# Eight-row tiles in two slots for a row-scaling kernel: initial * (X @ alphas) + X + bias

## The chip, the core and the metric

One Trainium2 chip; the program runs on one of its cores. The metric is the device time in microseconds. Three runs of the kernel before gave 946.18 to 946.55 us, with a median of 946.48.

## The reference

Everything is float32. `initial` and `X` are 16384 x 2048 (134.2 MB each), `alphas` is 2048 x 1, `bias` has 2048 elements:

```
scale = X @ alphas                      # one number per row
return initial * scale + X + bias
```

So each row of X is reduced to a dot product with alphas, that number scales the same row of initial, and X and the bias are added.

## The kernel before

Three engines do the work. SyncE (SP) issues the large transfers, all from one queue, in one written order. TensorE runs once, at the start: with a row of ones it copies alphas and then the bias to all 128 partitions, into two PSUM tensors, `alphas_all` and `bias_all` (L146, L150). ScalarE only issues the two small loads for that (L226, L227). VectorE does all the arithmetic.

A tile has 512 rows of the matrices: `ROWS` = 4 rows for each of 128 partitions, so that a partition's four rows are one unbroken run of 32 KB in HBM (`tile_of`, L74). A tile of one matrix is 4 MB, and there are 32 tiles. In SBUF there are `SLOTS` = 3 slots for X (`x_tiles`) and 3 for initial (`init_tiles`). The result is written over initial in its slot and stored from there.

VectorE does three things for each of the four rows in a partition, each over 128 x 2048 elements: `dot` (L159) multiplies the row of X by alphas and sums it into `scales`, `shift` (L165) adds the bias to X in place, and the mix (L180, in `mixes`) computes initial * scale + X into the initial slot. Its order is one tile ahead: the dots and shifts of tile n+1 come before the mixes of tile n. The first tile's dots all come before its shifts, since the bias arrives in PSUM later.

SP's order in its loop (L109 to L114) is, for each tile n in slot s: wait until the mixes of n are done, store n, load X of tile n+3 into the slot, wait until the store of n has landed (`stored[s]`), load initial of tile n+3. In the last tiles the order changes (L116 to L136): initial of tiles 30 and 31 is loaded late, and the last tile's initial and result move in five pieces (three single rows and two half rows), each with its own wait, as does `mix_last` (L186). The initial load of tile 2 waits for the bias to be spread (L105), since alphas and bias are staged in that slot.

VectorE waits for `x_loaded[s]` ahead of a tile's dots and for `init_loaded[s]` ahead of its mixes. DMA issues on SP do not block on the transfer; only the `wait_ge` lines do.

Of the kernel before, what the change touches and what calls it, by code (L numbers as in the profile page):

```python
# [7 lines left out]
PARTITIONS = 128  # L8
ROWS = 4
SLOTS = 3  # L10
BANK = 512
SPRAY = 16
PAD = 4
DMA_DONE = 16


def rec_scale_program(nc, initial, X, alphas, bias, out):
# [4 lines left out]

    B, D = X.shape
    TILE_ROWS = PARTITIONS * ROWS
    TILES = B // TILE_ROWS
    BANKS = D // BANK
    PREV, LAST = TILES - 2, TILES - 1
    PREV_SLOT, LAST_SLOT = PREV % SLOTS, LAST % SLOTS
    assert B % TILE_ROWS == 0 and D % BANK == 0 and D % SPRAY == 0
    assert 2 * BANKS <= 8  # L30


    PIECES = [(r, 0, D) for r in range(ROWS - 1)] + [(ROWS - 1, 0, D // 2), (ROWS - 1, D // 2, D // 2)]

    with ExitStack() as ctx:  # L35
        def sbuf(name, shape):
            return ctx.enter_context(nc.sbuf_tensor(name, shape, F32))

        def sem(name):
            return ctx.enter_context(nc.semaphore(name))  # L40

        x_tiles = sbuf("x_tiles", [PARTITIONS, SLOTS, ROWS, D])
        init_tiles = sbuf("init_tiles", [PARTITIONS, SLOTS, ROWS, D])
        products = sbuf("products", [PARTITIONS, D])
        scales = sbuf("scales", [PARTITIONS, SLOTS, ROWS])
        ones = sbuf("ones", [1, PARTITIONS])
        alphas_all = ctx.enter_context(nc.psum_tensor("alphas_all", [PARTITIONS, D], F32))
        bias_all = ctx.enter_context(nc.psum_tensor("bias_all", [PARTITIONS, D], F32))
# [15 lines left out]
        x_loaded = [sem(f"x_loaded{s}") for s in range(SLOTS)]  # L64
        init_loaded = [sem(f"init_loaded{s}") for s in range(SLOTS)]
        last_init_loaded = [sem(f"last_init_loaded{i}") for i in range(len(PIECES))]
        stored = [sem(f"stored{s}") for s in range(SLOTS)]
        last_stored = sem("last_stored")
        dots_done = sem("dots_done")
        shifts_done = sem("shifts_done")  # L70
        mixes_done = sem("mixes_done")
        last_mixes_done = sem("last_mixes_done")

        def tile_of(dram, n):  # L74
            return dram[bass.ds(n * TILE_ROWS, TILE_ROWS), :].rearrange("(p r) d -> p r d", p=PARTITIONS)

# [6 lines left out]
        @block.sync  # L83
        def _(sp):


            def load_x(n, s):
                sp.dma_start(x_tiles[:, s], tile_of(X, n)).then_inc(x_loaded[s], DMA_DONE)

            def load_init(n, s):  # L90
                sp.dma_start(init_tiles[:, s], tile_of(initial, n)).then_inc(init_loaded[s], DMA_DONE)

            def store(k, n, s):

                sp.wait_ge(mixes_done, k * (SLOTS * ROWS) + (s + 1) * ROWS)
                sp.dma_start(tile_of(out, n), init_tiles[:, s]).then_inc(stored[s], DMA_DONE)

            load_x(0, 0)
            load_init(0, 0)
            load_x(1, 1)  # L100
            for s in range(2, SLOTS):
                load_x(s, s)
                load_init(s - 1, s - 1)

            sp.wait_ge(bias_spread, BANKS)  # L105
            load_init(SLOTS - 1, SLOTS - 1)

            LOADS = PREV // SLOTS
            with sp.Fori(0, LOADS - 1) as k:  # L109
                for s in range(SLOTS):  # L110
                    store(k, k * SLOTS + s, s)
                    load_x(k * SLOTS + (s + SLOTS), s)
                    sp.wait_ge(stored[s], k * DMA_DONE + DMA_DONE)
                    load_init(k * SLOTS + (s + SLOTS), s)  # L114

            for n in range((LOADS - 1) * SLOTS, PREV):  # L116
                s, after = n % SLOTS, n + SLOTS
                store(n // SLOTS, n, s)
                if after < TILES:
                    load_x(after, s)  # L120
                if after < PREV:
                    sp.wait_ge(stored[s], len(range(s, after, SLOTS)) * DMA_DONE)
                    load_init(after, s)
                if after == LAST:

                    sp.wait_ge(stored[PREV_SLOT], PREV // SLOTS * DMA_DONE)
                    load_init(PREV, PREV_SLOT)
                    sp.wait_ge(stored[LAST_SLOT], LAST // SLOTS * DMA_DONE)
                    for i, (r, c, w) in enumerate(PIECES):
                        sp.dma_start(init_tiles[:, LAST_SLOT, r, c:c + w],  # L130
                                     tile_of(initial, LAST)[:, r, c:c + w]).then_inc(last_init_loaded[i], DMA_DONE)
            store(PREV // SLOTS, PREV, PREV_SLOT)
            for i, (r, c, w) in enumerate(PIECES):
                sp.wait_ge(last_mixes_done, i + 1)
                sp.dma_start(tile_of(out, LAST)[:, r, c:c + w],
                             init_tiles[:, LAST_SLOT, r, c:c + w]).then_inc(last_stored, DMA_DONE)  # L136
            for s in range(SLOTS):
                sp.wait_ge(stored[s], len(range(s, LAST, SLOTS)) * DMA_DONE)
            sp.wait_ge(last_stored, len(PIECES) * DMA_DONE)

# [12 lines left out]
        @block.vector  # L153
        def _(dve):
            def dot(n, s, r):
                if not isinstance(n, int) or n or r:

                    dve.wait_ge(dots_done, n * ROWS + r)
                nc.vector.tensor_tensor_reduce(  # L159
                    out=products[:], in0=x_tiles[:, s, r], in1=alphas_all[:], scale=1.0,  # L160
                    scalar=0.0, op0=ALU.mult, op1=ALU.add,
                    accum_out=scales[:, s, r:r + 1]).then_inc(dots_done, 1)

            def shift(s, r):
                nc.vector.tensor_tensor(x_tiles[:, s, r], x_tiles[:, s, r], bias_all[:],  # L165
                                        ALU.add).then_inc(shifts_done, 1)

            def dots_and_shifts(k, s):

                dve.wait_ge(x_loaded[s], k * DMA_DONE + DMA_DONE)  # L170
                for r in range(ROWS):
                    dot(k * SLOTS + s, s, r)
                    shift(s, r)

            def mixes(k, s):
                dve.wait_ge(dots_done, (k * SLOTS + s) * ROWS + ROWS)
                dve.wait_ge(shifts_done, (k * SLOTS + s) * ROWS + ROWS)
                dve.wait_ge(init_loaded[s], k * DMA_DONE + DMA_DONE)
                for r in range(ROWS):
                    nc.vector.scalar_tensor_tensor(  # L180
                        out=init_tiles[:, s, r], in0=init_tiles[:, s, r],
                        scalar=scales[:, s, r:r + 1], in1=x_tiles[:, s, r],
                        op0=ALU.mult, op1=ALU.add).then_inc(mixes_done, 1)

            def mix_last():
                dve.wait_ge(dots_done, TILES * ROWS)  # L186
                dve.wait_ge(shifts_done, TILES * ROWS)
                for i, (r, c, w) in enumerate(PIECES):
                    dve.wait_ge(last_init_loaded[i], DMA_DONE)
                    nc.vector.scalar_tensor_tensor(  # L190
                        out=init_tiles[:, LAST_SLOT, r, c:c + w], in0=init_tiles[:, LAST_SLOT, r, c:c + w],
                        scalar=scales[:, LAST_SLOT, r:r + 1], in1=x_tiles[:, LAST_SLOT, r, c:c + w],
                        op0=ALU.mult, op1=ALU.add).then_inc(last_mixes_done, 1)

            nc.vector.memset(ones[:], 1.0).then_inc(ones_ready, 1)  # L195

            dve.wait_ge(alphas_spread, BANKS)
            dve.wait_ge(x_loaded[0], DMA_DONE)
            for r in range(ROWS):
                dot(0, 0, r)  # L200
            dve.wait_ge(bias_spread, BANKS)
            for r in range(ROWS):
                shift(0, r)
            mixes(0, 0)
            dots_and_shifts(0, 1)
            PERIODS = PREV // SLOTS
            with dve.Fori(0, PERIODS) as k:

                for s in range(1, SLOTS - 1):
                    dots_and_shifts(k, s + 1)  # L210
                    mixes(k, s)
                dots_and_shifts(k + 1, 0)
                mixes(k, SLOTS - 1)
                dots_and_shifts(k + 1, 1)
                mixes(k + 1, 0)
            for n in range(PERIODS * SLOTS + 1, LAST):
                dots_and_shifts((n + 1) // SLOTS, (n + 1) % SLOTS)
                mixes(n // SLOTS, n % SLOTS)
            mix_last()

        @block.scalar
# [6 lines left out]

# [26 lines left out]
```

## Time and profile before

| | us |
|---|---|
| Median of three runs | 946.48 |
| Profiled execution, device time | 946.8 |
| Profiled execution, span | 945.0 |
| VectorE busy in the span | 856.7 (91%) |
| SP's DMA queue, share of 16 engines | 99.2% |
| Moved | 402.68 MB, mean 426 GB/s |

The span runs from the first to the last recorded event of one profiled execution; the device time of that execution is 1.8 us longer. VectorE's busy time counts its instructions alone. The share of a DMA queue is the time that its packets took, over the time of all 16 DMA engines; a packet is one contiguous run on one partition, or one engine's completion signal (under 512 bytes).

### The profile page before, as it was taken

What the parts mean: (1) busy time and instruction counts of PE and PEld (TensorE: products, weight loads), DVE (VectorE), ACT (ScalarE), POOL (GpSimd) and SP (SyncE); (2) the same over time, 40 slices, a digit from 0 to 9 for tenths busy, and PEclk for the clock granted to TensorE, in tenths of its full rate; (3) what the DMA queues carried; (4) which work ended last, traced back from release to release, by engine and by line L of the source; (5) the groups of instructions that cost most, each with busy time, mean ns of one, the idle gap of its engine ahead of it and who ended that gap; (6) DMA issues with size and microseconds to landing.
All of it is one profiled execution on the core that took longest, in us unless ns stands there. A gap on an engine that the chain in (4) does not pass through costs nothing. (4 is left out here: it accounts for less than half of the span.)

```text
span 945.0 us, 1102 instructions
## 1 busy us (share of the span) xinstructions
PE 14.0 (1%) x16; PEld 5.1 (1%) x16; DVE 856.7 (91%) x514; POOL 0.2 (0%) x4
## 2 busy tenths in 40 slices
PE   5000000000000000000000000000000000000000
PEld 2000000000000000000000000000000000000000
DVE  3999999889899989989899988999898999999994
POOL 0000000000000000000000000000000000000000
DMA  9999999999999999999999999999999999998988
GB/s 400 422 422 440 424 440 426 437 427 440 427 437 429 436 430 436 430 434 430 436 430 437 429 437 427 437 430 437 427 438 426 440 427 438 426 438 387 423 355 355
DMA packets 15041, 402.68 MB, mean 426 GB/s; under 512 B 1696, under 2 KB 1728, under 8 KB 2240
## 3 DMA queue, kind: packets, MB, share of 16 engines
q1 hardware_dynamic: 14976, 402.66, 99.2%
q10 hardware_dynamic: 64, 0.02, 0.0%
q14 instruction: 1, 0.01, 0.0%
HBM read 268.45 MB, written 134.22 MB: 426 GB/s over the span
## 5 line engine op out<-in xcount | busy, mean ns | idle before, releaser
L159 DVE CUSTOM_DVE_ANT_0 products<-x_tiles,alphas_all 128x2048 f32<-128x2048 f32 x128 | 292.0, 2281 | 74.9 <-DMA x_tiles<-in_r_X_dram 60.4
L165 DVE TENSOR_TENSOR x_tiles<-x_tiles,bias_all 128x2048 f32<-128x2048 f32 x128 | 291.9, 2282 | 0.0
L180 DVE SCALAR_TENSOR_TENSOR init_tiles<-init_tiles,scales,x_tiles 128x2048 f32<-128x2048 f32 x124 | 283.1, 2345 | 0.1
L159 DVE DVE_READ_ACCUMULATOR2_ANT scales<- 128x1 f32 x128 | 10.5, 82 | 0.0
L190 DVE SCALAR_TENSOR_TENSOR init_tiles<-init_tiles,scales,x_tiles 128x2048 f32<-128x2048 f32 (+1 forms) x5 | 9.3, 1916 | 0.0
L146 PE MATMUL alphas_all<-init_tiles,ones 1*128 1x512 f32 x8 | 7.2, 1072 | 8.2 <-DMA init_tiles<-in_L_rec_alphas_dram 8.2
L150 PE MATMUL bias_all<-init_tiles,ones 1*128 1x512 f32 x8 | 7.0, 1056 | 0.0
L150 PEld LDWEIGHTS bias_all<-init_tiles,ones 1*128 1x128 f32 x8 | 2.7, 332 | 4.2 <-issue 4.2
L146 PEld LDWEIGHTS alphas_all<-init_tiles,ones 1*128 1x128 f32 x8 | 2.5, 325 | 11.3 <-issue 11.3
L195 DVE MEMSET ones<- 1x128 f32 x1 | 0.2, 165 | 0.8 <-PEq L242 0.8
L242 POOL MEMSET const-bfloat16-1.0<- 128x1 bf16 x1 | 0.1, 102 | 0.0
L242 POOL MEMSET const-uint8-127<- 128x1 uint8 x1 | 0.1, 102 | 0.0
L242 POOL MEMSET const-float32-0.0<- 128x1 f32 x1 | 0.1, 99 | 0.2 <-issue 0.2
L242 POOL MEMSET const-float32-1.0<- 128x1 f32 x1 | 0.1, 99 | 0.0
## 6 DMA issues: line engine op xcount, KB each, us to landing
x_tiles<-in_r_X_dram SPq DMA_DIRECT2D x32, 4096.0 KB, 30.6
init_tiles<-in_r_initial_dram SPq DMA_DIRECT2D x31, 4096.0 KB, 19.4
out_dram<-init_tiles SPq DMA_DIRECT2D x31, 4096.0 KB, 21.4
init_tiles<-in_r_initial_dram SPq DMA_DIRECT2D x3, 1024.0 KB, 24.1
out_dram<-init_tiles SPq DMA_DIRECT2D x3, 1024.0 KB, 11.6
init_tiles<-in_r_initial_dram SPq DMA_DIRECT2D x2, 512.0 KB, 27.4
out_dram<-init_tiles SPq DMA_DIRECT2D x2, 512.0 KB, 12.0
init_tiles<-in_L_rec_alphas_dram ACTq DMA_DIRECT2D x1, 8.0 KB, 7.3
```

The lines of the kernel that those rows point to most:

```text
L146: nc.tensor.matmul(alphas_all[:, b * BANK:(b + 1) * BANK], ones[:], bank_of_row(alphas_row, b), start=True, stop=True).then_inc(alphas_spr ...
L150: nc.tensor.matmul(bias_all[:, b * BANK:(b + 1) * BANK], ones[:], bank_of_row(bias_row, b), start=True, stop=True).then_inc(bias_spread, 1)
L159: nc.vector.tensor_tensor_reduce(out=products[:], in0=x_tiles[:, s, r], in1=alphas_all[:], scale=1.0, scalar=0.0, op0=ALU.mult, op1=ALU.ad ...
L165: nc.vector.tensor_tensor(x_tiles[:, s, r], x_tiles[:, s, r], bias_all[:], ALU.add).then_inc(shifts_done, 1)
L180: nc.vector.scalar_tensor_tensor(out=init_tiles[:, s, r], in0=init_tiles[:, s, r], scalar=scales[:, s, r:r + 1], in1=x_tiles[:, s, r], op0 ...
L190: nc.vector.scalar_tensor_tensor(out=init_tiles[:, LAST_SLOT, r, c:c + w], in0=init_tiles[:, LAST_SLOT, r, c:c + w], scalar=scales[:, LAST ...
L195: nc.vector.memset(ones[:], 1.0).then_inc(ones_ready, 1)
L242: nc = _bacc.Bacc("TRN2", target_bir_lowering=False, num_devices=1)
```

## The change

The tile becomes twice as tall: `ROWS` = `HALVES` x `HALF_ROWS` = 2 x 4 = 8 rows per partition, 16 tiles, and `SLOTS` = 2. Initial and the result move in transfers of 8 MB, with 64 KB per partition. X moves in halves of 4 MB: four of a partition's eight rows, so 32 KB out of each 64 KB, into one of two half buffers (`x_halves`). SBUF use is the same: two X halves instead of three X tiles, four halves' worth of initial in place of three tiles.

VectorE finishes each half before it begins the next: dots and shifts of a half, then its mixes. SP's order per tile n is now: wait for the mixes of the first half of tile n-1, load the first X half of n, wait until the store of tile n-2 has landed, load initial of n, wait for the mixes of the second half of n-1, load the second X half of n, store n-1. The last tile's result is stored in two halves, and no transfer is smaller than 4 MB.

```diff
-ROWS = 4
-SLOTS = 3
+HALF_ROWS = 4
+HALVES = 2
+SLOTS = 2
...
-        x_tiles = sbuf("x_tiles", [PARTITIONS, SLOTS, ROWS, D])
+        x_halves = sbuf("x_halves", [PARTITIONS, HALVES, HALF_ROWS, D])
...
+            def load_x(n, h):
+                sp.dma_start(x_halves[:, h], tile_of(X, n)[:, half(h)]).then_inc(x_loaded[h], DMA_DONE)
...
+            def wait_mixes(n, h):
+
+                sp.wait_ge(mixes_done, n * ROWS + (h + 1) * HALF_ROWS)
+
+            def store(n, s):
                 sp.dma_start(tile_of(out, n), init_tiles[:, s]).then_inc(stored[s], DMA_DONE)
 
             load_x(0, 0)
             load_init(0, 0)
+            load_x(0, 1)
+
+            sp.wait_ge(bias_spread, BANKS)
+            load_init(1, 1)
+            wait_mixes(0, 0)
+            load_x(1, 0)
+            wait_mixes(0, 1)
             load_x(1, 1)
...
+            store(0, 0)
+
+            with sp.Fori(1, PASSES) as k:
                 for s in range(SLOTS):
...
+                    n = k * SLOTS + s
+                    wait_mixes(k * SLOTS + (s - 1), 0)
+                    load_x(n, 0)
+
+                    sp.wait_ge(stored[s], k * DMA_DONE)
+                    load_init(n, s)
+                    wait_mixes(k * SLOTS + (s - 1), 1)
+                    load_x(n, 1)
+                    store(k * SLOTS + (s - 1), (s - 1) % SLOTS)
+
+            for h in range(HALVES):
+                wait_mixes(LAST, h)
+                sp.dma_start(tile_of(out, LAST)[:, half(h)],
+                             init_tiles[:, LAST % SLOTS, half(h)]).then_inc(last_stored, DMA_DONE)
...
             dve.wait_ge(bias_spread, BANKS)
-            for r in range(ROWS):
+            for r in range(HALF_ROWS):
                 shift(0, r)
-            mixes(0, 0)
+            mixes(0, 0, 0, 0)
             dots_and_shifts(0, 1)
...
+            mixes(0, 0, 0, 1)
+            for h in range(HALVES):
+                dots_and_shifts(1, h)
+                mixes(1, 0, 1, h)
+            with dve.Fori(1, PASSES) as k:
+                for s in range(SLOTS):
+                    for h in range(HALVES):
+                        dots_and_shifts(k * SLOTS + s, h)
+                        mixes(k * SLOTS + s, k, s, h)
```

## Rows read from the trace of the kernel before

**Rows 1.** The page's head, VectorE's busy time, and the transfer rate in 40 slices.
```profile
span 945.0 us, 1102 instructions
PE 14.0 (1%) x16; PEld 5.1 (1%) x16; DVE 856.7 (91%) x514; POOL 0.2 (0%) x4
...
GB/s 400 422 422 440 424 440 426 437 427 440 427 437 429 436 430 436 430 434 430 436 430 437 429 437 427 437 430 437 427 438 426 440 427 438 426 438 387 423 355 355
```

**Rows 2.** The page's DMA queues: packets, MB, share of 16 engines.
```profile
q1 hardware_dynamic: 14976, 402.66, 99.2%
```

**Rows 3.** Waits: who waited for whom, us in total, times, longest.
```profile
DVE products L159 <- DMA x_tiles<-in_r_X_dram: 60.4, 26, 2.8
...
SPq L91 <- DMA out_dram<-init_tiles: 549.0, 27, 28.1
SPq L96 <- DVE init_tiles L180: 290.9, 31, 28.2
```

**Rows 4.** Windows: length, busy by engine, clock, DMA share, GB/s.
```profile
102.00:865.00 763.00, 0.00 (x0) 0.00 (x0) 704.86 (x422) 0.00 (x0) 1.00 1.00 433
...
865.00:868.00 3.00, 0.00 (x0) 0.00 (x0) 2.62 (x2) 0.00 (x0) 1.00 0.20 87
...
918.00:924.00 6.00, 0.00 (x0) 0.00 (x0) 6.00 (x4) 0.00 (x0) 1.00 0.00 0
...
935.00:943.00 8.00, 0.00 (x0) 0.00 (x0) 0.00 (x0) 0.00 (x0) 1.00 1.00 413
```

**Rows 5.** Timeline of SP's queue: start, duration (to the end of the group), what.
```profile
2.80 19.73 SPq L91 DMA_DIRECT2D init_tiles<-in_r_initial_dram  x2
42.90 0.36 SPq L96 DMA_DIRECT2D out_dram<-init_tiles  x1
...
72.11 0.34 SPq L91 DMA_DIRECT2D init_tiles<-in_r_initial_dram  x1
...
101.72 0.33 SPq L91 DMA_DIRECT2D init_tiles<-in_r_initial_dram  x1
...
801.93 0.33 SPq L91 DMA_DIRECT2D init_tiles<-in_r_initial_dram  x1
...
831.00 0.33 SPq L91 DMA_DIRECT2D init_tiles<-in_r_initial_dram  x1
...
879.79 2.27 SPq L130 DMA_DIRECT2D init_tiles<-in_r_initial_dram  x5
896.68 27.02 SPq L96 DMA_DIRECT2D out_dram<-init_tiles  x2
925.62 7.44 SPq L135 DMA_DIRECT2D out_dram<-init_tiles  x5
```

**Rows 6.** DMA issues, 922 to 925 and 932 to 934 us: KB, us to landing.
```profile
out_dram<-init_tiles SPq DMA_DIRECT2D x1, 4096.0 KB, 11.2
...
out_dram<-init_tiles SPq DMA_DIRECT2D x1, 512.0 KB, 12.0
```

**Rows 7.** Timeline of VectorE: start, duration, what, idle time before it.
```profile
24.59 8.88 DVE L165 TENSOR_TENSOR x_tiles<-x_tiles,bias_all 128x2048 f32<-128x2048 f32 x4
33.57 9.14 DVE L180 SCALAR_TENSOR_TENSOR init_tiles<-init_tiles,scales,x_tiles 128x2048 f32<-128x2048 f32 x4
42.62 2.28 DVE L159 CUSTOM_DVE_ANT_0 products<-x_tiles,alphas_all 128x2048 f32<-128x2048 f32 x1
...
77.87 9.13 DVE L180 SCALAR_TENSOR_TENSOR init_tiles<-init_tiles,scales,x_tiles 128x2048 f32<-128x2048 f32 x4
...
782.71 2.29 DVE L159 CUSTOM_DVE_ANT_0 products<-x_tiles,alphas_all 128x2048 f32<-128x2048 f32 x1 [2.29 <-DMA x_tiles<-in_r_X_dram]
...
914.20 9.13 DVE L180 SCALAR_TENSOR_TENSOR init_tiles<-init_tiles,scales,x_tiles 128x2048 f32<-128x2048 f32 x4
923.25 9.26 DVE L190 SCALAR_TENSOR_TENSOR init_tiles<-init_tiles,scales,x_tiles 128x2048 f32<-128x2048 f32 x5
```

**Rows 8.** DMA packets from 102 to 865 us, and from 935 to 943 us.
```profile
DMA packets 11320, 330.04 MB, mean 433 GB/s; under 512 B 1248, under 2 KB 1248, under 8 KB 1248
...
DMA packets 545, 3.31 MB, mean 413 GB/s; under 512 B 64, under 2 KB 64, under 8 KB 219
```

More of the change, by code:

```diff
@@ L23, in rec_scale_program @@
     B, D = X.shape
+    ROWS = HALVES * HALF_ROWS
     TILE_ROWS = PARTITIONS * ROWS
@@ L26, in rec_scale_program @@
     BANKS = D // BANK
[L27 to L33, printed above, removed]
+    PASSES = TILES // SLOTS
+    LAST = TILES - 1
+    assert B % TILE_ROWS == 0 and D % BANK == 0 and D % SPRAY == 0 and TILES % SLOTS == 0
+    assert 2 * BANKS <= 8 and PASSES > 2
     with ExitStack() as ctx:
@@ L40, in sem @@
             return ctx.enter_context(nc.semaphore(name))
-        x_tiles = sbuf("x_tiles", [PARTITIONS, SLOTS, ROWS, D])
+        x_halves = sbuf("x_halves", [PARTITIONS, HALVES, HALF_ROWS, D])
         init_tiles = sbuf("init_tiles", [PARTITIONS, SLOTS, ROWS, D])
         products = sbuf("products", [PARTITIONS, D])
-        scales = sbuf("scales", [PARTITIONS, SLOTS, ROWS])
+        scales = sbuf("scales", [PARTITIONS, HALVES, HALF_ROWS])
         ones = sbuf("ones", [1, PARTITIONS])
@@ L63, in rec_scale_program @@
         alphas_spread, bias_spread = sem("alphas_spread"), sem("bias_spread")
-        x_loaded = [sem(f"x_loaded{s}") for s in range(SLOTS)]
+        x_loaded = [sem(f"x_loaded{h}") for h in range(HALVES)]
         init_loaded = [sem(f"init_loaded{s}") for s in range(SLOTS)]
-        last_init_loaded = [sem(f"last_init_loaded{i}") for i in range(len(PIECES))]
         stored = [sem(f"stored{s}") for s in range(SLOTS)]
@@ L71, in rec_scale_program, with half @@
         mixes_done = sem("mixes_done")
-        last_mixes_done = sem("last_mixes_done")
         def tile_of(dram, n):
             return dram[bass.ds(n * TILE_ROWS, TILE_ROWS), :].rearrange("(p r) d -> p r d", p=PARTITIONS)
+        def half(h):
+            return slice(h * HALF_ROWS, (h + 1) * HALF_ROWS)
         def bank_of_row(row, b):
@@ L84, in _ @@
         def _(sp):
-            def load_x(n, s):
-                sp.dma_start(x_tiles[:, s], tile_of(X, n)).then_inc(x_loaded[s], DMA_DONE)
+            def load_x(n, h):
+                sp.dma_start(x_halves[:, h], tile_of(X, n)[:, half(h)]).then_inc(x_loaded[h], DMA_DONE)
             def load_init(n, s):
                 sp.dma_start(init_tiles[:, s], tile_of(initial, n)).then_inc(init_loaded[s], DMA_DONE)
-            def store(k, n, s):
-                sp.wait_ge(mixes_done, k * (SLOTS * ROWS) + (s + 1) * ROWS)
+            def wait_mixes(n, h):
+                sp.wait_ge(mixes_done, n * ROWS + (h + 1) * HALF_ROWS)
+            def store(n, s):
                 sp.dma_start(tile_of(out, n), init_tiles[:, s]).then_inc(stored[s], DMA_DONE)
@@ L99, in _ @@
             load_init(0, 0)
-            load_x(1, 1)
[L101 to L109, printed above, removed]
-                for s in range(SLOTS):
[L111 to L136, printed above, removed]
+            load_x(0, 1)
[4 more added lines that the diff above has]
+            wait_mixes(0, 1)
@@ L137, in _ @@
+            for h in range(HALVES):
+                wait_mixes(LAST, h)
+                sp.dma_start(tile_of(out, LAST)[:, half(h)],
+                             init_tiles[:, LAST % SLOTS, half(h)]).then_inc(last_stored, DMA_DONE)
             for s in range(SLOTS):
                 sp.wait_ge(stored[s], len(range(s, LAST, SLOTS)) * DMA_DONE)
-            sp.wait_ge(last_stored, len(PIECES) * DMA_DONE)
+            sp.wait_ge(last_stored, HALVES * DMA_DONE)
         @block.tensor
@@ L154, in _, with dot @@
         def _(dve):
-            def dot(n, s, r):
-                if not isinstance(n, int) or n or r:
-                    dve.wait_ge(dots_done, n * ROWS + r)
+            def dot(rows_done, h, r):
+                if rows_done is not None:
+                    dve.wait_ge(dots_done, rows_done)
                 nc.vector.tensor_tensor_reduce(
-                    out=products[:], in0=x_tiles[:, s, r], in1=alphas_all[:], scale=1.0,
+                    out=products[:], in0=x_halves[:, h, r], in1=alphas_all[:], scale=1.0,
@@ L161, in dot, with shift @@
                     scalar=0.0, op0=ALU.mult, op1=ALU.add,
-                    accum_out=scales[:, s, r:r + 1]).then_inc(dots_done, 1)
-            def shift(s, r):
-                nc.vector.tensor_tensor(x_tiles[:, s, r], x_tiles[:, s, r], bias_all[:],
+                    accum_out=scales[:, h, r:r + 1]).then_inc(dots_done, 1)
+            def shift(h, r):
+                nc.vector.tensor_tensor(x_halves[:, h, r], x_halves[:, h, r], bias_all[:],
                                         ALU.add).then_inc(shifts_done, 1)
-            def dots_and_shifts(k, s):
-                dve.wait_ge(x_loaded[s], k * DMA_DONE + DMA_DONE)
-                for r in range(ROWS):
-                    dot(k * SLOTS + s, s, r)
-                    shift(s, r)
@@ L175, in mixes, with dots_and_shifts @@
-            def mixes(k, s):
-                dve.wait_ge(dots_done, (k * SLOTS + s) * ROWS + ROWS)
-                dve.wait_ge(shifts_done, (k * SLOTS + s) * ROWS + ROWS)
+            def dots_and_shifts(n, h):
+                dve.wait_ge(x_loaded[h], n * DMA_DONE + DMA_DONE)
+                for r in range(HALF_ROWS):
+                    dot(n * ROWS + (h * HALF_ROWS + r), h, r)
+                    shift(h, r)
+            def mixes(n, k, s, h):
+                dve.wait_ge(dots_done, n * ROWS + (h + 1) * HALF_ROWS)
+                dve.wait_ge(shifts_done, n * ROWS + (h + 1) * HALF_ROWS)
@@ L178, in mixes @@
                 dve.wait_ge(init_loaded[s], k * DMA_DONE + DMA_DONE)
-                for r in range(ROWS):
+                for r in range(HALF_ROWS):
+                    row = init_tiles[:, s, h * HALF_ROWS + r]
                     nc.vector.scalar_tensor_tensor(
-                        out=init_tiles[:, s, r], in0=init_tiles[:, s, r],
-                        scalar=scales[:, s, r:r + 1], in1=x_tiles[:, s, r],
+                        out=row, in0=row, scalar=scales[:, h, r:r + 1], in1=x_halves[:, h, r],
@@ L183, in mixes @@
                         op0=ALU.mult, op1=ALU.add).then_inc(mixes_done, 1)
[L185 to L193, printed above, removed]
@@ L198, in _ @@
             dve.wait_ge(x_loaded[0], DMA_DONE)
-            for r in range(ROWS):
-                dot(0, 0, r)
+            for r in range(HALF_ROWS):
+                dot(r if r else None, 0, r)
             dve.wait_ge(bias_spread, BANKS)
-            for r in range(ROWS):
+            for r in range(HALF_ROWS):
                 shift(0, r)
-            mixes(0, 0)
+            mixes(0, 0, 0, 0)
             dots_and_shifts(0, 1)
[L206 to L219, printed above, removed]
+            mixes(0, 0, 0, 1)
[7 more added lines that the diff above has]
+                        mixes(k * SLOTS + s, k, s, h)
         @block.scalar
```

## The prediction

> **What bounds the kernel now.** I read the page's head and transfer rate first. VectorE is busy 91% of a span of 945.0 us, but the DMA rate hardly leaves 430 GB/s until the last slices [rows 1], and the SP queue's packets fill 99.2% of what 16 engines have [rows 2]. The waits say the same: VectorE waits for X 60.4 us in all, while SP waits 549.0 us for a store to land [rows 3]. The windows show 433 GB/s from 102 to 865 us and, near the end, six microseconds with nothing at all in flight (918 to 924) [rows 4]. So the middle is bound by transfers, and time can come back only from the holes in the stream or from a faster stream.
>
> I count in units of 4 MB, one tile of four rows in one direction: 96 units for X, initial and the result. SP issues an initial load the moment the store ahead of it has landed, so those issues date landings: 801.93 and 831.00 are 29.07 us apart for three units, 9.69 us each [rows 5]. The issue at 879.79 marks the landing of store 28: 31 X, 30 initial and 29 stores, unit 90 of 96 [rows 5]. Six more at 9.69 would end at 937.9. The last piece was issued at about 932.6 (its group ends at 933.06, and one issue is about 0.5) [rows 5] and took 12.0 to land [rows 6], so 944.6: 6.7 us late, with 0.4 between it and the span's end.
>
> Where the 6.7 are: VectorE mixed tile 30 only at 914.20 to 923.25, after the 17.6 us of tile 31's dots and shifts [rows 7]. Store 30 was issued at about 923.35 (the group that ends at 923.70, less one issue) [rows 5], and by then every other transfer had landed; the zero window is that wait [rows 4]. A 4 MB store issued into an empty queue lands 11.2 us later [rows 6], so 934.5, and the rest of the loss is the last tile's small pieces, moved at 413 GB/s [rows 4]. The slow window at 865 to 868 is not a second loss of this kind: some of the 16 engines had drained and the last had not, because store 28 lands on the beat, five units after the store that landed at 831.00 (831.00 + 48.5 = 879.5 against 879.79) [rows 5]. It shows that engines lie up to some 3 us apart. The landing of the last one counts.
>
> **VectorE's part.** Two tiles' dots and shifts take 77.87 - 42.62 = 35.25, so four rows take 17.62; four mixes take 42.62 - 33.57 = 9.05 [rows 7]. The old order puts another tile's dots between a tile's shifts and its mixes; the new one mixes straight behind the shifts. At 24.59 to 33.57 that is seen once: the mix starts 0.10 after the last shift ends, where rows in a stream overlap by 0.08 (four mixes in 9.14 busy, but 9.05 from one group to the next), so 0.18 more per half [rows 7]. A half costs 26.85, 32 of them 859 us, two of them 53.7 in the 58.15 us (six units) that the stream needs for an eight-row tile. The 0.18 is hidden by a wait of 2.3 per four rows seen at 782.71 [rows 7]; uncovered it would be 5.8 in all. The last mixes in five pieces took 9.26, four whole ones 9.13 [rows 7]: 0.1 saved.
>
> **Start, walked through.** The new queue is X(0,0), initial 0 (2 units), X(0,1), initial 1 (2), X(1,0), X(1,1), store 0 (2), X(2,0). Initial 1 waits for the bias as initial 2 did, issued by 22.53 [rows 5], with units 1 to 4 still moving. Unit 7 (X(1,0), before store 0) lands at 72.11 [rows 5]; thus unit 3 at 33.3 and unit 4 at 43.0, by 9.7 each. The first mixes start at 33.57 as before. X(0,1) at 43.0 costs VectorE 0.4, then a half: 69.85. SP follows a mix by 0.28 (42.62 to 42.90) [rows 5, 7]: X(1,1) issued at 70.1, able to land at 81.3 even in an empty queue; the stream would bring it at 81.8. Covered by 0.5. X(1,0) at 72.11 plus a half is 99.0, X(2,0) issued at 99.2, able to land at 110.4, against 110.9 to 111.4 (store 1, unit 10, landed at 101.72 [rows 5]). Covered by 0.5 to 1. Initial 2 waits for store 0, which has X(2,0) behind it. From then VectorE gains 58.15 - 53.7 = 4.5 per tile and has caught up by tile 5. So the start costs nothing, and the bounds are 0 (the old start has no hole to give back) and plus 2, if both covers fail by a microsecond; I take 0.
>
> **Steady stretch.** Count from the landing of X(n,0). Initial n lands at 19.4, X(n,1) at 29.1, store n-1 at 48.5, X(n+1,0) at 58.15. VectorE: dots to 17.6, mixes 19.4 to 28.45, second half 29.1 to 55.95, then 2.2 idle. SP issues X(n+1,0) at 28.7 and X(n+1,1) at 56.2, 18 and 20 us before the queue needs them. The one added wait in the middle of SP's list is for the store of two tiles before; the next X(.,1) and store stand behind it, but it ends at 48.5, with X(n+1,0) in the queue (cover 9.7 - 1.5 - 0.2 = 8). That is the cover that every initial load has today. SP issues 65 large transfers (32 of X, 16 of initial, 17 of the result) for 104 (32, 36, 36); an issue is 0.33 to 0.36 in a queue that waits most of the time [rows 3, 5], so this is nothing. Dropping a slot of X costs nothing while the 18 us hold.
>
> **End.** X(15,1) lands at t. Behind it stand store 14 (two units) and both halves of store 15: t + 38.8. VectorE ends its last half at t + 26.85, SP issues at t + 27.1, and an empty queue would land it at t + 38.3. Covered by 0.5: the 6.7 us go, and what is late next is the stream itself. The bounds are 4.7 and 6.7 (the cover broken by 2 us, or not).
>
> **Runs of 64 KB.** No row shows one. From 102 to 865 us 11,320 - 1,248 data packets of 32 KB took 763 x 16 / 10,072 = 1,212 ns each; from 935 to 943 us 481 packets of 6,880 bytes on average took 266 ns [rows 4, 8]. The line through both has 14.7 ns that don't grow with size. Initial and the result have 64 units of 8 runs per engine; half of these 512 go: 3.8 us at most, 0 at least if the 64 KB are cut in two. A window of 8 us holds 30 packets per engine, so an edge of one packet is 9 ns; the long row is the surer one, and I take 1.5. On the bad side, engines that now lie 3 us apart in packets of 1.2 us might lie 6 apart: plus 3.
>
> The Trainium skill (DMA: Bandwidth & Descriptors, "Where 436 GB/s comes from") puts the ceiling at 435.2 GB/s. The 433 of the steady window agree with it; an estimate by that page is 402.68 MB / 435.2 = 925 us against 930 at 433, so longer runs could give 5 us and no more.
>
> **Sum.** 945.0 - 6.7 + 0 - 1.5 = 936.8 span. The profiled execution was 946.8, 1.8 over its span, and the median of the runs 946.48, 0.3 below it: 936.8 + 1.8 - 0.3 = 938.3 us.
>
> **Rivals.** (A) The forecast, 0.66: 935.5 to 940.5.
> (B) Thin covers break, 0.17. For: they are 0.5 us at three places, and engines lie microseconds apart. Against: SP, VectorE and the stream all count from the same last engine. Price: 3 of spread and 1.5 at the start: 942.8.
> (C) The runs are cut to 32 KB packets, so this part doesn't do what it says, 0.06: plus 1.5, 939.8.
> (D) Slower, 0.11: X's halves are 32 KB out of every 64, so a partition no longer reads one unbroken stretch, and all engines step at twice the distance. The nearest row is the last tile's pieces, short runs out of a longer row: 413 against 433 GB/s, 4.8% [rows 4]. On X's 32 units (310 us) that is 15 us: 953. From 0.26 us per X unit (2.6%: 945.0 - 936.8 over 32) the gain is eaten. Against: the packets' fixed cost explains that row without any pattern.
> The Trainium skill (DMA: Bandwidth & Descriptors, "Latency and other measured facts") lists copies that fall from 214 to 207 GB/s per direction at a row pitch of 512 KiB, and further at more. No run here shows it; were its 3% to meet X alone, an estimate is plus 10 us, 948.6, were it to meet all 96 units plus 30.
>
> About 0.2% (1.9 us) is what a measurement can tell. Faster by more: A, C and most of B, 0.84; within: 0.05; slower: 0.11. The range 935.0 to 943.5 holds A, B and C.
>
> **What the profile will show.** If right: no empty window before the end, rate 433 to 434 in the middle, waits of VectorE for initial near 1.8 and for X near 0.7 and 2.2, 9,360 packets on SP's queue (4,096 of X, 2,048 of initial, 2,176 of the result, 16 for each of 65 transfers), and a last store issue within 0.7 us of the moment the queue would run dry. B shows as low windows near 70 and 100 us or VectorE ending last; C as 13,330 packets, all of 32 KB; D as under 430 GB/s in the middle. The prediction falls if initial loads are issued more than 8 us after their store lands, or VectorE never catches up.

## The result, and the profile after

The changed kernel takes 939.62 us (median of four runs, 939.13 to 939.92) against 946.51 for the kernel before beside it: a ratio of 0.9924, 95% interval 0.9912 to 0.9936. That is 7 us, or 0.76%, faster. The forecast was 938.3 with a range of 935.0 to 943.5. The profiled execution took 939.13, with a span of 937.3 against a forecast of 936.8; it was the fastest of the four.

The page's head, VectorE's line, the transfer rate and SP's DMA queue, as in [rows 1, 2]:

```profile
span 937.3 us, 999 instructions
...
PE 14.0 (1%) x16; PEld 5.1 (1%) x16; DVE 859.0 (92%) x513; POOL 0.2 (0%) x4
...
GB/s 403 447 403 403 442 438 413 447 442 411 440 426 431 442 447 411 436 432 443 425 447 420 428 450 439 414 433 433 431 445 442 415 436 449 425 428 442 421 435 366
...
q1 hardware_dynamic: 9360, 402.66, 99.6%
```

The packets are the 9,360 forecast: the 64 KB runs do move as single packets. The low slices before the end in [rows 1] (387, 355, 355) are one, 366; in return slices 3 and 4 are at 403, where the kernel before had 422 and 440. A rate counts a packet in the slice or window in which it starts, so short windows are coarse, and a figure well above 433 is no speed. The waits (us in total, times, longest), as in [rows 3]:

```profile
DVE products L151 <- DMA x_halves<-in_r_X_dram: 31.6, 23, 2.2
DVE init_tiles L173 <- DMA init_tiles<-in_r_initial_dram: 17.1, 11, 1.6
...
DVE init_tiles L173 <- DVE x_halves L157: 0.4, 2, 0.2
...
SPq L89 <- DVE init_tiles L173: 573.8, 30, 29.5
SPq L92 <- DMA out_dram<-init_tiles: 238.8, 14, 19.3
...
SPq L131 <- DMA out_dram<-init_tiles: 11.3, 1, 11.3
```

VectorE's waits are short and on the transfers' side. Behind a half's last shift the mixes start about 0.1 us later (twice 0.2), and a half without waits takes the 26.85 us forecast (98.22 to 125.07). One tile of VectorE's timeline shows all three waits, forecast as 2.2, 1.8 and 0.65 us, where they first come, in tile 5:

```profile
288.70 2.29 DVE L151 CUSTOM_DVE_ANT_0 products<-x_halves,alphas_all 128x2048 f32<-128x2048 f32 x1 [2.19 <-DMA x_halves<-in_r_X_dram]
308.01 9.14 DVE L173 SCALAR_TENSOR_TENSOR init_tiles<-init_tiles,scales,x_halves 128x2048 f32<-128x2048 f32 x4 [1.59 <-DMA init_tiles<-in_r_initial_dram]
317.62 2.29 DVE L151 CUSTOM_DVE_ANT_0 products<-x_halves,alphas_all 128x2048 f32<-128x2048 f32 x1 [0.47 <-DMA x_halves<-in_r_X_dram]
```

Windows, as in [rows 4] (length, busy by engine, clock, DMA share, GB/s), and the packets of the long one, as in [rows 8]:

```profile
70.00:72.00 2.00, 0.00 (x0) 0.00 (x0) 0.64 (x1) 0.00 (x0) 1.00 0.88 262
...
78.00:82.00 4.00, 0.00 (x0) 0.00 (x0) 4.00 (x4) 0.00 (x0) 1.00 1.00 270
...
102.00:865.00 763.00, 0.00 (x0) 0.00 (x0) 718.56 (x430) 0.00 (x0) 1.00 1.00 433
...
918.00:924.00 6.00, 0.00 (x0) 0.00 (x0) 6.00 (x4) 0.00 (x0) 1.00 0.99 426
...
930.00:937.00 7.00, 0.00 (x0) 0.00 (x0) 0.00 (x0) 0.00 (x0) 1.00 0.72 309
...
DMA packets 7595, 330.53 MB, mean 433 GB/s; under 512 B 836, under 2 KB 836, under 8 KB 836
```

The empty window from 918 to 924 us is full. Two slow places are new, at 70 to 72 and at 78 to 82. In the second the engines' share is 1.00, so they are not idle: 270 GB/s for 4 us are two packets of 32 KB per engine, so each took 1.9 us, where the steady stretch has 1.2. With each packet's bytes spread over the time that it took, the trace gives a loss of 1.1 us at 70.1 to 74.4, of which 0.5 is idle, and of 1.5 us at 78.5 to 83.4, with no idle time.

SP's queue, as in [rows 5] (an issue of initial behind a store wait dates that store's landing):

```profile
103.75 0.34 SPq L92 DMA_DIRECT2D init_tiles<-in_r_initial_dram  x1
...
162.10 0.33 SPq L92 DMA_DIRECT2D init_tiles<-in_r_initial_dram  x1
...
336.95 0.33 SPq L92 DMA_DIRECT2D init_tiles<-in_r_initial_dram  x1
...
859.53 0.33 SPq L92 DMA_DIRECT2D init_tiles<-in_r_initial_dram  x1
...
897.84 27.74 SPq L127 DMA_DIRECT2D out_dram<-init_tiles  x2
```

They split the 7.7 us between the spans. In the forecast's units of 4 MB, 103.75 is the landing of unit 10, which before was at 101.72: the start is 2.0 slower. 859.53 is unit 88 (30 X, 30 initial, 28 of the result); before, unit 90 at 879.79 less two units of 9.69 gives 860.4. So the middle takes 755.8 for 758.7: 2.9 faster. From unit 88 to the end it is 77.8 for 84.6: 6.8 faster. 2.0 - 2.9 - 6.8 = -7.7. The 860.4 is reckoned back; the kernel before's own completion packets date unit 88 at 860.1, which would move 0.3 from the middle to the end.

### The profile page after: what moved, and what is told of

Read it like the earlier page. It is cut to its first block and busy times, and to the rows that moved or that the text cites. A ratio compares the mean times of both kernels' runs of the same rounds, so it can differ in the third digit from the quotient of the medians.

```text
span 937.3 us, 999 instructions
## 1 busy us (share of the span) xinstructions
PE 14.0 (1%) x16; PEld 5.1 (1%) x16; DVE 859.0 (92%) x513; POOL 0.2 (0%) x4
## 3 DMA queue, kind: packets, MB, share of 16 engines
q1 hardware_dynamic: 9360, 402.66, 99.6%
## 5 line engine op out<-in xcount | busy, mean ns | idle before, releaser
L151 DVE CUSTOM_DVE_ANT_0 products<-x_halves,alphas_all 128x2048 f32<-128x2048 f32 x128 | 292.1, 2282 | 46.1 <-DMA x_halves<-in_r_X_dram 31.6
L173 DVE SCALAR_TENSOR_TENSOR init_tiles<-init_tiles,scales,x_halves 128x2048 f32<-128x2048 f32 x128 | 292.5, 2347 | 19.3 <-DMA init_tiles<-in_r_initial_dram 17.1
L157 DVE TENSOR_TENSOR x_halves<-x_halves,bias_all 128x2048 f32<-128x2048 f32 x128 | 291.9, 2283 | 0.0
L138 PEld LDWEIGHTS alphas_all<-init_tiles,ones 1*128 1x128 f32 x8 | 2.5, 325 | 11.3 <-issue 11.3
```

The source lines that it names most:

```text
L138: nc.tensor.matmul(alphas_all[:, b * BANK:(b + 1) * BANK], ones[:], bank_of_row(alphas_row, b), start=True, stop=True).then_inc(alphas_spr ...
L151: nc.vector.tensor_tensor_reduce(out=products[:], in0=x_halves[:, h, r], in1=alphas_all[:], scale=1.0, scalar=0.0, op0=ALU.mult, op1=ALU.a ...
L157: nc.vector.tensor_tensor(x_halves[:, h, r], x_halves[:, h, r], bias_all[:], ALU.add).then_inc(shifts_done, 1)
L173: nc.vector.scalar_tensor_tensor(out=row, in0=row, scalar=scales[:, h, r:r + 1], in1=x_halves[:, h, r], op0=ALU.mult, op1=ALU.add).then_in ...
```

## The experiments

Each is an edit of the kernel after, unless it says otherwise. As the kernel before ran beside each at slightly different times (946.5 to 947.2), small differences between experiments are best read from the ratios to it; the kernel after has 0.9924.

**What the 64 KB runs are worth.** Initial and the result in two transfers each, half a tile's rows at a time:

```diff
-                sp.dma_start(init_tiles[:, s], tile_of(initial, n)).then_inc(init_loaded[s], DMA_DONE)
+                for h in range(HALVES):
+                    sp.dma_start(init_tiles[:, s, half(h)], tile_of(initial, n)[:, half(h)]).then_inc(init_loaded[s], DMA_DONE)
```

(the same for the store, and twice the counts in the waits).

> The kernel after, with initial and the result moved as two transfers of four rows each (32 KB out of each 64 KB per partition), in the same place of the queue. Theory (64 KB runs are worth something): a packet of 64 KB takes 2,419 ns against 2 x 1,212, which over 256 pairs per engine is 1.4 us, and the engines lie about 1 us further apart at the end, so the time is 1.4 to 2.8 us longer than that of the kernel after (939.6): 941.0 to 942.4, and initial loads in the steady stretch are issued 58.15 us apart instead of 58.06. Rival (the middle stretch gained only from order and fewer small transfers): within 0.5 us of the kernel after, steps of 58.06.

Measured: 940.53, ratio 0.9939, 0.0015 or 1.4 us over the kernel after (0.9 by the two medians; the theory had 1.4 to 2.8). The 95% intervals overlap (0.9925 to 0.9952, and 0.9912 to 0.9936), so the time alone does not settle it, and the steps below must. Then the same with four transfers of two rows, so runs of 16 KB:

> The kernel after with initial and the result in four transfers of two rows per partition each, in the same places: runs of 16 KB out of each 64. Against runs of 32 KB it adds 512 packets per engine. If a packet's fixed part is 5.5 ns (2 x 1,212 against 2,419): 2.8 us over the run with halves, 943.3. If it is 14.7 ns, the forecast's upper bound: 7.5 us, 948. If only the number of transfers counted and not the runs: as the run with halves plus at most 1 us.

Measured: 943.74, ratio 0.9966, 2.6 us over the halves. The two ends of nine steady steps of six units, of the halves, then of the quarters:

```profile
336.93 0.88 SPq L93 DMA_DIRECT2D init_tiles<-in_r_initial_dram  x2
...
860.53 0.87 SPq L93 DMA_DIRECT2D init_tiles<-in_r_initial_dram  x2
```

```profile
338.35 1.91 SPq L93 DMA_DIRECT2D init_tiles<-in_r_initial_dram  x4
...
863.59 1.90 SPq L93 DMA_DIRECT2D init_tiles<-in_r_initial_dram  x4
```

A step is 58.06 us with 64 KB runs (336.95 to 859.53), 58.18 with 32 KB and 58.36 with 16 KB. From 64 to 32 KB a step has 16 packets per engine more, from 32 to 16 another 32: 7.2 and 5.7 ns per packet, completions included. The runs are worth 0.11 x 16 steps, 1.8 us. Shorter runs came with more transfers in both experiments, but the packets' own times in the steady stretch tell the two apart: in the median 2,418 ns for 64 KB, 1,213 for 32 KB and 611 for 16 KB, so 8 and 9 ns for each cut, and 9 ns for a completion. Of a step's 113 ns some 18 are the two more completions per engine; the rest goes with the runs. The rival (only order and number of transfers) falls. The halves also settle the forecast's slower case: there all three matrices move 32 KB out of each 64, and the step is 58.18, where the kernel before, with unbroken partitions, had 58.26 from 335.87 to 801.93 us (58.14 in the forecast's 29.07 us).

**The hole at the end, alone.** The kernel before, with the last pass of VectorE's loop written out and two lines swapped:

```diff
+            k = PERIODS - 1
...
+                mixes(k, s)
+            dots_and_shifts(k + 1, 0)
+            mixes(k, SLOTS - 1)
+            mixes(k + 1, 0)
+            dots_and_shifts(k + 1, 1)
```

> The kernel before with one thing changed: VectorE mixes tile 30 ahead of tile 31's dots and shifts, so store 30 is issued 17.6 us earlier, at about 906. Theory (the hole from 918 to 924 us is the gain of the end): the hole goes, the last piece lands with the stream at 938 to 939, span 938.5 to 939.5, time 940.0 to 941.0, 5.5 to 6.5 us faster than before. Rival (the wait only moves, VectorE's last mixes still end at 932.5 and the last pieces are late then): less than 3 us faster, with another hole after 925.

Measured: 941.89, ratio 0.9953, so 4.5 us faster than before instead of 5.5 to 6.5. Its wait for initial and its last mixes:

```profile
DVE init_tiles L180 <- DMA init_tiles<-in_r_initial_dram: 2.7, 1, 2.7
```

```profile
925.41 9.27 DVE L190 SCALAR_TENSOR_TENSOR init_tiles<-init_tiles,scales,x_tiles 128x2048 f32<-128x2048 f32 x5
```

The mixes of tile 30, now first, had to wait 2.7 us for initial 30, so VectorE ended at 934.7 instead of 932.5 and the last small pieces came after it. From 927 to 931 us its queue is short of work again (share 0.64). Neither the theory's 5.5 to 6.5 us nor the rival's "less than 3" had the size. Most of the gain of the whole change can be had from two swapped lines; the rest of the end needs a queue that has other work while VectorE finishes.

**The cover at the end.** The last tile stored whole:

```diff
-            for h in range(HALVES):
-                wait_mixes(LAST, h)
...
+            wait_mixes(LAST, HALVES - 1)
+            sp.dma_start(tile_of(out, LAST), init_tiles[:, LAST % SLOTS]).then_inc(last_stored, DMA_DONE)
```

> The kernel after with the last tile stored in one transfer of 8 MB after its second half's mixes, instead of two of 4 MB. Theory (the first half's store is what covers VectorE's last half): the queue runs dry after store 14, 8.2 us before the store can start, and 8 MB follow; last landing at the issue plus 20.9 instead of 11.2, so 9 to 10 us longer: 948 to 950 us. Rival (the end is bound by VectorE's last mixes in any case): the store's own length counts only in part, under 5 us longer.

Measured: 948.39, ratio 1.0014: 8.5 to 8.8 us longer than the kernel after, slower than the kernel before. Its window:

```profile
917.00:925.00 8.00, 0.00 (x0) 0.00 (x0) 7.99 (x4) 0.00 (x0) 1.00 0.00 0
```

Eight empty microseconds against the 8.2 expected. The gain of the whole change hangs on storing the first half of the last tile early.

**The cover in the middle.** Per tile, the store wait and initial ahead of the first X half:

```diff
-                    load_x(n, 0)
-
                     sp.wait_ge(stored[s], k * DMA_DONE)
                     load_init(n, s)
+                    load_x(n, 0)
```

> The kernel after with one pair of SP's steps swapped: per tile, the wait for the store of two tiles before and the initial load come ahead of the load of the first X half, so nothing stands behind that store in the queue while SP waits for it (the loop is written out, which changes no transfer). Theory (the first X half is the cover of the store wait): the queue runs dry 14 times, for 0.2 us of SP and 1.5 us until an idle queue delivers, so 1.7 x 14 = 24 us longer, about 963 us, and more if restarts find slow packets as at 71 us (0.6 us each: 972). Rival (the engines end 3 us apart, so those that finish early lose nothing that the last one doesn't lose anyway, and the wait is hidden): under 8 us longer.

Measured: 1005.32, ratio 1.0615. The rival falls, and the theory has the sign but not the size: 66 us instead of 24 to 32. Two of its rows on SP, then three windows:

```profile
411.65 0.33 SPq L92 DMA_DIRECT2D init_tiles<-in_r_initial_dram  x1
...
473.42 0.33 SPq L92 DMA_DIRECT2D init_tiles<-in_r_initial_dram  x1
```

```profile
449.00:453.00 4.00, 0.00 (x0) 0.00 (x0) 4.00 (x4) 0.00 (x0) 1.00 0.94 262
...
471.00:475.00 4.00, 0.00 (x0) 0.00 (x0) 4.00 (x4) 0.00 (x0) 1.00 0.72 246
...
980.00:991.00 11.00, 0.00 (x0) 0.00 (x0) 10.91 (x5) 0.00 (x0) 1.00 0.00 0
```

A tile takes 61.8 us, 3.7 over 58.06, so 52 over 14 tiles. Only part of it is the dry spell at the store wait (471 to 475: 4 x (1 - 246/433) = 1.7 us); a slow place of the same kind as at 78 to 82 us follows in every tile (449 to 453: 1.6 us), where the queue goes from the second X half to the store. By the packets' own times they are 2.5 us (1.8 of it idle) and 1.4, which make up the 3.7. The 11 empty microseconds near the end had not been expected: the first X half now stands two units later, and VectorE ends too late for the last store.

**The 2 us of the start.** First idea: X(1,1) meets a queue that has just run dry. Tile 0's result is stored in halves, the first right behind X(1,0):

```diff
             load_x(1, 0)
+            sp.dma_start(tile_of(out, 0)[:, half(0)], init_tiles[:, 0, half(0)]).then_inc(first_stored, DMA_DONE)
             wait_mixes(0, 1)
             load_x(1, 1)
-            store(0, 0)
+            sp.dma_start(tile_of(out, 0)[:, half(1)], init_tiles[:, 0, half(1)]).then_inc(stored[0], DMA_DONE)
+            sp.wait_ge(first_stored, DMA_DONE)
```

> The kernel after with tile 0's result stored in two halves, the first one issued behind X(1,0) at about 43 us, so the queue has 4 MB more when X(1,1) is issued at 69.6. Theory 1 (the start lost 2 us, since X(1,1) reached a queue that was just running dry: slow windows at 71 to 72 and 78 to 82): initial load 2 is issued 1.5 to 2.5 us earlier than at 103.75, and the time is 1.5 to 2.5 us shorter, 937.1 to 938.1. Theory 2 (engines are slow at the first change from loads to stores, whatever stands in the queue): the slow window moves to the first half store, about 70 us, and the time is within 0.7 us of the kernel after, 939.0 to 939.9.

Measured: 939.20, ratio 0.9923: no gain. SP's rows and the windows:

```profile
101.94 0.34 SPq L93 DMA_DIRECT2D init_tiles<-in_r_initial_dram  x1
...
163.67 0.33 SPq L93 DMA_DIRECT2D init_tiles<-in_r_initial_dram  x1
```

```profile
67.00:70.00 3.00, 0.00 (x0) 0.00 (x0) 2.54 (x2) 0.00 (x0) 1.00 0.89 240
...
100.00:104.00 4.00, 0.00 (x0) 0.00 (x0) 4.00 (x4) 0.00 (x0) 1.00 0.93 328
```

The start is indeed 1.8 us earlier, at 101.94, but the next step takes 61.73 instead of 58.35 and gives it all back, with slow places at other spots. Of these 3.4 us, 1.9 are the last of the 16 engines falling further behind the first: by their completion packets 2.4 us further in that step, in the kernel after 0.5. Theory 2 had the time right and the slow place near 70; that more follow was in neither. Swapping X(1,1) and store 0 instead:

> The kernel after with tile 0's store issued ahead of X(1,1) instead of behind it; all else the same. At 70 us the queue then goes from loads to the first store at once, as it runs dry, and X(1,1) lands 19.4 us later, about 102, so VectorE waits some 3 us for it, with time in hand later. Theory 1 (the start loses about 1.5 us because a load that sits between a short dry spell and the first store is moved slowly, 78 to 82 us at 270 GB/s): that patch goes, and the time is 1 to 2 us shorter, 937.6 to 938.6. Theory 2 (the 16 engines, still in step, pay once or twice for the first changes of direction, wherever they stand): slow windows turn up elsewhere before 150 us, and the time stays within 0.7 us of 939.6.

Measured: 940.76, ratio 0.9934, about 1 us worse. Store 0 lands early (initial 2 at 98.95), the step behind it takes 64.79 (to 163.74), and slow places turn up elsewhere, the largest at 136 to 142 us:

```profile
136.00:142.00 6.00, 0.00 (x0) 0.00 (x0) 6.00 (x5) 0.00 (x0) 1.00 1.00 311
```

Theory 1 falls. Theory 2 has the slow places, but not the time: 1.1 us over 939.6 instead of 0.7 at most. The slow places move with the first changes of direction, and in all these kernels the loss remains.

Is it that the 16 engines are in step then? To put 8 of them behind, an extra unused load on 8 partitions was put behind X(0,0), of 32 and then of 64 KB per partition:

```diff
             load_x(0, 0)
+            sp.dma_start(init_tiles[64:72, 1, 0:HALF_ROWS], tile_of(initial, 0)[64:72, 0:HALF_ROWS]).then_inc(offset_done, DMA_DONE)
...
             sp.wait_ge(bias_spread, BANKS)
+            sp.wait_ge(offset_done, DMA_DONE)
```

> The kernel after with one extra load at the start, behind X(0,0): 8 partitions of 32 KB, not used by anything, so 8 of the 16 engines move one packet (1.2 us) more than the others and are out of step with them from the start. Theory (the slow patch at 78 to 82 us comes from all 16 engines passing from loads to the first store in step): the patch is weaker, over 320 GB/s instead of 270, and the start ends earlier; the time is 0 to 1.5 us shorter than 939.6, since the extra packet itself costs the last engine up to 1.2. Rival (the patch has nothing to do with the step): 270 GB/s stays, and the time is 0.6 to 1.2 us longer.

> The same with 64 KB on each of the 8 partitions: half of the engines are 2.4 us behind. Theory: the patch is weaker still or gone; initial load 2 is issued at about 103 to 104, and the time is within 1 us of 939.6, as 2.4 us of extra work on the last engines is bought back. Rival: the patch stays, and the time is 1.2 to 2.4 us longer.

Measured: 945.40 and 951.17, ratios 0.998 and 1.0041, so 5.3 and 11 us longer than the kernel after: as tests of the step both failed, since the extra load was far dearer than its 1.2 or 2.4 us. The third attempt writes to partitions 32, 36, ... 60 (`[32:64:4, 1]`):

> As the run with 64 KB on each of 8 partitions, but the partitions are 32, 36, ... 60 instead of 64 to 71, so each of the 8 engines writes to a group of four partitions of its own. Two questions. First, the extra 512 KB cost 11.5 us on neighbouring partitions: if it was that few partitions take writes slowly from many engines, this one costs at most 2.4 us (two packets on 8 engines) and the window 12 to 22 us stays over 400 GB/s; if any load on 8 partitions is slow, it is 11 us again, 951. Second, if it costs little, 8 engines are 2.4 us behind when the first store is reached: theory (in step), the patch of 270 GB/s before the first store is weaker than 320, time 939 to 940.5; rival, it stays, time 941 to 942.

Measured: 941.73, ratio 0.9942. Windows of the 64 KB load on neighbouring partitions, then of that on partitions apart:

```profile
12.00:22.00 10.00, 10.00 (x12) 3.36 (x11) 6.09 (x5) 0.00 (x0) 1.00 1.09 111
```

```profile
12.00:22.00 10.00, 10.00 (x12) 3.33 (x11) 6.60 (x5) 0.00 (x0) 1.00 1.15 498
...
80.00:84.00 4.00, 0.00 (x0) 0.00 (x0) 4.00 (x4) 0.00 (x0) 1.00 0.99 279
```

The extra load is now cheap, and the slow place stays: 279 GB/s from 80 to 84 with a share of 0.99, a loss of 1.4 us by the packets' own times where the kernel after has 1.5. But the queue ran dry in between, at 70 to 74 us (254 GB/s, share 0.69), which may have put the engines in step again. So both edits together, meant to avoid the dry spell:

> The last run (64 KB more on 8 engines, partitions 32 to 60) and tile 0's store in halves together: the queue no longer runs dry at 71 us, which in the last run put the engines back in step before the first store. Theory (in step): the three slow places of the run with halves alone (67 to 70 at 240 GB/s, 100 to 104, 136 to 142 us) weaken; the time is 939.2 to 940.5, under the 1.2 to 2.4 us that the extra packets cost. Rival: the places stay as slow, and the time is 941 to 942.

Measured: 942.27, ratio 0.995:

```profile
68.00:72.00 4.00, 0.00 (x0) 0.00 (x0) 3.81 (x2) 0.00 (x0) 1.00 0.90 303
...
100.00:104.00 4.00, 0.00 (x0) 0.00 (x0) 4.00 (x4) 0.00 (x0) 1.00 0.74 254
...
139.00:143.00 4.00, 0.00 (x0) 0.00 (x0) 4.00 (x4) 0.00 (x0) 1.00 0.92 262
```

The time is nearest the rival's (941 to 942). The dry spell did not go: it moved to 100 us (share 0.74; some 1.5 us idle by the packets' own times), so only the first place tests the theory, and there the loss is 1.0 us against 1.1 in the run with halves alone. The last place has 1.3 against 0.9. The theory of engines in step did not pass a test, though none was clean: the 8 engines put behind were still in step with each other. The cause stays open; the runs show where the slow places are, not why.

No version beat the kernel after by more than the measurement can tell (939.20 against 939.62, ratios 0.9923 and 0.9924).

## Why the prediction was right, point by point

- **The end.** The forecast took 6.7 us for the hole and the pieces; 6.8 were measured from unit 88 on. The last store was issued at about 925.2 (its issue ends at 925.58) and landed 11.3 after that end, at 936.9: 11.6 in all, where an idle queue needs 11.2 [rows 6]. So the cover held, by about as little as forecast. The whole last store shows that this cover is worth 8.5 us or more, the swapped mixes that the hole came from VectorE's order.
- **The middle.** 2.9 us where the forecast had 1.5 for the runs. The new window has 7,595 - 836 = 6,759 data packets and 330.53 MB, hence 3,328 of 64 KB and 3,431 of 32 KB. At 1,212 ns for the latter, the former took (763 x 16,000 - 3,431 x 1,212) / 3,328 = 2,419 ns, 5 ns less than two short ones; the packets' own times say 8 and the steps of the experiments 7. So 1.4 to 1.8 us. The 1.5 was a choice between 0 and 3.8 and not worked out, so its size is in part luck; what was sound is the reason to choose low, a window too short for the 14.7 ns. The rest, 1.1 to 1.5 us, is not from the runs, since the halves have it too (unit 10 to unit 88 in 860.53 - 103.38 = 757.2 against 758.7). It is a term that the forecast took as unchanged or worse ("might lie 6 apart: plus 3"): how far the last of the 16 engines is behind the first. By the completion packets, the first engine needs 755.7 us from unit 10 to unit 88 in the kernel before, 756.0 in the halves and 754.6 in the kernel after, and the last one falls behind by 2.7, 1.1 and 1.2 more (from 1.2 to 3.9, 1.4 to 2.5 and 1.7 to 2.9 us). Half of the kernel before's 2.7 comes by about 220 us, where it took 58.8 and 58.7 per six units. Why the engines drift apart, and less in the new order, no run shows.
- **The start, the step that missed.** The forecast took 0 with a bound of plus 2, "if both covers fail by a microsecond"; it is plus 2.0, mostly by another way, and nearer to rival B, which had 1.5 at the start and a low window near 70. The second cover, near 100 us, held. The first was all but used up: the forecast dated X(1,0) by the old kernel's 72.11, but it landed at 71.36, when VectorE started on it:

```profile
71.36 2.29 DVE L151 CUSTOM_DVE_ANT_0 products<-x_halves,alphas_all 128x2048 f32<-128x2048 f32 x1 [1.76 <-DMA x_halves<-in_r_X_dram]
```

  So the queue ran short earlier (1.1 us lost, 0.5 of it idle), and then X(1,1), issued at about 69.6, took 14.1 us to land:

```profile
x_halves<-in_r_X_dram SPq DMA_DIRECT2D x1, 4096.0 KB, 14.1
```

  against the 11.2 of [rows 6]. The sum let an idle queue's landing stand for any queue's; here, with a store behind the load, it did not hold (1.5 us lost). The kernel before had a milder slow place at its own first change of direction, at 59 to 61 us:

```profile
59.00:61.00 2.00, 0.00 (x0) 0.00 (x0) 2.00 (x2) 0.00 (x0) 1.00 0.97 262
```

  One packet of 32 KB per engine took 1.9 us there, and 0.7 us was lost: the 0.7 that unit 7 was late, and the hole that the forecast said the old start did not have. It stood in the old trace and was not read. 1.1 + 1.5 - 0.7 = 1.9 of the 2.0; why the packets are slow there stays open.
- **The steady stretch.** Right, within some 0.2 us, in each wait (2.19, 1.59 and 0.47 us for 2.2, 1.8 and 0.65), in the tile by which VectorE catches up, and in that the new wait for the store costs nothing while an X half stands behind it. The swapped order shows what that is worth: 52 us in the middle, more than twice the 24 of the same arithmetic, as slow places join each dry spell.
- **The slower case** (X's halves as 32 KB out of 64) and the cut runs are excluded by the halves' steps and by the packet count. The forecast weighed the Trainium skill's falling rates at large row pitches (DMA: Bandwidth & Descriptors, "Latency and other measured facts"); at this pitch of 64 KB the trace has 433 GB/s, and no such loss.
- **The sum.** 0 + 2.0 - 2.9 - 6.8 = -7.7 against 0 - 1.5 - 6.7 = -8.2: two misses of 2.0 and 1.4 us nearly cancel, so the half microsecond on the span looks better than its terms, and that is luck. The median is 1.3 us over the forecast, since the profiled execution was the fastest of its four, where the forecast had put the median 0.3 below the profiled one.

## What to carry to other kernels

In a kernel bound by transfers, date the landings, count transfers as equal units, and look for the place where the queue is empty: here one swap of order at the end was worth 4.5 us, and longer runs 1.4 to 1.8. For each wait on a landing, ask what stands behind it in the queue; one transfer of 4 MB there was worth 66 us, 52 of them in the middle. A dry spell cost about twice its reckoned length here (52 us for 24), so a thin cover deserves a price above its gap. Before a row of the old trace dates something in the new order, ask what slow place that row already contains.

## What the runs showed of the hardware

- A load on 8 neighbouring partitions (64 to 71), 512 KB in all, made the whole stream 11 us late, at 111 GB/s for ten microseconds; the same bytes on 8 partitions four apart (32 to 60) left that window at 498, as the kernel after has 478 there (both 434 with each packet's bytes spread over its time). This fits the Trainium skill (SBUF — State Buffer, "Door 1: The DMA port swizzle"), by which four neighbouring partitions share one DMA port: 64 to 71 are two ports, 32 to 60 in steps of four are eight. The two loads also read different places in HBM, and no run separates that.
- At the first change from loads to stores, and at the next one behind a dry spell, a window of 4 us has some 260 to 280 GB/s with a share near 1.0: packets of 32 KB take about 1.9 us in the mean instead of 1.2, rather than the queue being empty. In the steady stretch of the kernel after, with a change of direction every 19 to 39 us, this costs nothing that shows (steps of 58.06).
- The engines drift apart: in the kernel before, the completions of one transfer lie 0.6 us apart at 61 us and 3.9 at 860. A dry spell brings them together again: the last store's in the kernel after lie 0.6 apart, those of the store ahead of it 2.9.
